# Expert layers: one core's low halves, normalisation and weight splits placed on other engines and units

## The diff under test

POOL makes its half of `gl` in two operations of 512 columns each instead of one of 1,024. In layers 1 to 3 ACT normalises the next step's tokens, with a scale and a bias, where DVE did it. For layer 0 the moments of each token are not taken again: `expert_scale` works out the second deviation from the variance that is known. The first block is normalised, transposed and split while the self attention still runs, and late blocks of the attended tokens go from ACT to DVE. The low parts of the expert weights are made in the second and fourth unit of a step, where it was the third and fourth, and PE waits for them expert by expert, where it waited for all sixteen before step 7.

```diff
+        SCALED = HEAD + 2 * RSTD_STEPS + 4
+        LATE_R = SCALED + NT - HEAD + RSTD_STEPS
+        LATE_SCALED = LATE_R + RSTD_STEPS + 3
+
+        def expert_scale(dve, own, base):
+
+            dve.wait_ge(e_ln, base)
+            dve.scalar_tensor_tensor(vE[:, own], mv3[:, own, 1], 1.0, rs3[:, own], ALU.mult, ALU.mult).then_inc(e_ln, 1)
+            dve.wait_ge(e_ln, base + 1)
+            dve.scalar_tensor_tensor(vE[:, own], vE[:, own], 1.0, rs3[:, own], ALU.mult, ALU.mult).then_inc(e_ln, 1)
+            dve.wait_ge(e_ln, base + 2)
+            inverse_deviation(dve, seed, rsE[:, own], rwE[:, own], rt3[:, own], vE[:, own], e_ln, base + 2)
+            dve.scalar_tensor_tensor(rrE[:, own], rs3[:, own], 1.0, rsE[:, own], ALU.mult, ALU.mult).then_inc(e_ln, 1)
+
+        def normalise_first(dve, n):
+
+            dve.wait_ge(e_ln, SCALED if 4 * n + 4 <= HEAD else LATE_SCALED)
+            wait(dve, d_xT, n)
+            for k in range(4):
+                t = 4 * n + k
+                dve.tensor_scalar(xc[:, k, :], xs[:, t, :], mv3[:, t, 0:1], rrE[:, t:t + 1],
+                                  ALU.subtract, ALU.mult).then_inc(d_x, 1)
+
+        def tokens_high(act, n):
+
+            act.wait_ge(d_xT, n + 1)
+            act.activation(xh[n % 2][:, :], bank[6][:, :], ACT.Copy).then_inc(d_xh, 1)
+
+        def tokens_low(dve, n):
+
+            dve.wait_ge(d_xh, n + 1)
+            dve.tensor_tensor(xl[n % 2][:, :], bank[6][:, :], xh[n % 2][:, :], ALU.subtract).then_inc(d_xl, 1)
...
                                 act.wait_ge(c_s, HEAD + 4)
                                 act.wait_ge(e_ln, HEAD + RSTD_STEPS + 1)
-                                for t in range(8):
+                                for t in range(4):
                                     attended(act, t)
                             if at == (NBLK, 0):
                                 act.activation(warm[:, :], gain[:, 0:1], ACT.Gelu)
+                                for t in range(4, 8):
+                                    attended(act, t)
+                            if at == (NBLK, 1):
+                                tokens_high(act, 0)
                                 high_weights(act, 2)
-                            if at == (NBLK, 1):
-                                for t in range(8, 12):
-                                    attended(act, t)
                             if at == (NBLK, 2):
...
                                 inverse_deviation(dve, seed, rs3[:, a], rw3[:, a], rt3[:, a], mv3[:, a, 1], e_ln, HEAD)
                                 dve.scalar_tensor_tensor(nb3[:, a], mv3[:, a, 0], -1.0, rs3[:, a], ALU.mult, ALU.mult).then_inc(e_ln, 1)
+                            if at == (7, 3):
+                                expert_scale(dve, slice(0, HEAD), HEAD + RSTD_STEPS + 1)
                             if at == (NBLK, 0):
-
-                                dve.wait_ge(d_hs, 8)
-                                for k in range(8):
-                                    dve.bn_stats(st8[:, k, :], hs[:, k, :]).then_inc(d_ln, 1)
-                                dve.wait_ge(d_ln, 8)
-                                for k in range(8):
-                                    dve.bn_aggr(mv8[:, k // 4, k % 4, :], st8[:, k, :]).then_inc(d_ln, 1)
-                            if at == (NBLK, 1):
-                                flat = lambda r: r[:, :, :].rearrange("p i k -> p (i k)")
-                                dve.wait_ge(d_ln, 16)
-                                inverse_deviation(dve, seed, flat(rs8), flat(rw8), flat(rt8),
-                                                  mv8[:, :, :, 1].rearrange("p i k -> p (i k)"), d_ln, 16)
-                                for k in range(4):
-                                    dve.tensor_scalar(xc[:, k, :], hs[:, k, :], mv8[:, 0, k, 0:1], rs8[:, 0, k:k + 1],
-                                                      ALU.subtract, ALU.mult).then_inc(d_x, 1)
-                            if at in ((7, 3), (NBLK, 1)):
-                                le = (7, NBLK).index(at[0])
-                                dve.wait_ge(e_b1, le + 1)
-                                low_weights(dve, le)
-                    def attended_late():
-                        b = slice(HEAD, NT)
-                        done = HEAD + RSTD_STEPS + 1
-                        for t in range(HEAD, NT):
-                            dve.bn_aggr(mv3[:, t, :], st2[:, t, :]).then_inc(e_ln, 1)
-                        dve.wait_ge(e_ln, done + NT - HEAD)
-                        inverse_deviation(dve, seed, rs3[:, b], rw3[:, b], rt3[:, b], mv3[:, b, 1], e_ln, done + NT - HEAD)
-                        dve.scalar_tensor_tensor(nb3[:, b], mv3[:, b, 0], -1.0, rs3[:, b], ALU.mult, ALU.mult).then_inc(e_ln, 1)
-
+                                normalise_first(dve, 0)
+                                for le in range(2):
+                                    dve.wait_ge(e_b1, le + 1)
+                                    low_weights(dve, le)
+                            if at == (NBLK, 2):
+                                tokens_low(dve, 0)
                     blocks(step, prepare)(dve)
-                    dve.wait_ge(c_st, 2 * NT)
-                    attended_late()
...
+                            if at == (NBLK, 1):
+                                pe.wait_ge(d_x, 4)
+                                pe.wait_ge(c_oc, NT)
+                                for k in range(4):
+                                    last = pe.transpose(bank[6][:, k * P:(k + 1) * P], xc[:, k, :], ident[:, :])
+                                last.then_inc(d_xT, 1)
...
                     blocks(step)(pe)
-                    pe.wait_ge(d_x, 4)
-                    pe.wait_ge(c_oc, NT)
-                    for k in range(4):
-                        last = pe.transpose(bank[6][:, k * P:(k + 1) * P], xc[:, k, :], ident[:, :])
-                    last.then_inc(d_xT, 1)
...
-                        if splits and split and e in split_units:
+                        if split and cur and 1 <= cur.n <= (LE - E) // 2 and e in split_units:
                             split(eng, 2 * cur.n + (E - 2 + split_units.index(e)))
...
                 run(0, 0, False)
-                for s in range(1, 1 + SPLITS):
-                    run(0, s, False, splits=True)
-                if ready:
-                    ready()
-                for s in range(1 + SPLITS, NSTEP - 2):
+                for s in range(1, NSTEP - 2):
                     run(0, s, s >= LAST - 1)
...
                             h = FC // 2
                             pool.wait_ge(d_hi, 2 * u.n + 1)
                             wait(pool, d_y, u.n - 1)
-                            pool.tensor_tensor(gl[u.m2][:, 0:h, :], gf[u.m2][:, 0:h, :], gh[u.m2][:, 0:h, :],
-                                               ALU.subtract).then_inc(d_loP, 1)
+                            for c in range(h):
+                                pool.tensor_tensor(gl[u.m2][:, c, :], gf[u.m2][:, c, :], gh[u.m2][:, c, :],
+                                                   ALU.subtract).then_inc(d_loP, 1)
...
+                    def normalise(f):
+
+                        act.wait_ge(d_ln, LNS * (f.n - NBLK) + LNS)
+                        wait(act, d_xT, f.n)
+                        for k in range(4):
+                            act.activation(xc[:, k, :], hs[:, 4 * f.block + k, :], ACT.Identity,
+                                           scale=rs4[f.m2][:, k:k + 1], bias=nb4[f.m2][:, k:k + 1]).then_inc(d_x, 1)
+
...
-                                    wait(act, d_loP, u.n - 1)
+                                    wait(act, d_loP, 2 * u.n - 2)
...
-                        if f and e == 1:
-                            act.wait_ge(d_xT, f.n + 1)
+                        if u and f and e == 0 and f.layer:
+                            normalise(f)
+                        if u and f and e == 1:
                             wait(act, d_h, FC * E * (f.n - 1))
-                            act.activation(xh[f.m2][:, :], tbk[:, :], ACT.Copy).then_inc(d_xh, 1)
-                        if f and e == 1 and not u:
+                            tokens_high(act, f.n)
+                        if not u and f and e == 1:
                             high_weights(act, 3)
-                            for t in range(12, 16):
-                                attended(act, t)
                         at = (u.step.n, e) if u and isinstance(u.step.n, int) else None
                         if at in LATER:
-                            if LATER[at][0] == HEAD:
-                                act.wait_ge(e_ln, HEAD + RSTD_STEPS + 1 + NT - HEAD + RSTD_STEPS + 1)
                             for t in range(*LATER[at]):
...
-                    LATER = {(1, 1): (16, 20), (1, 3): (20, 24), (2, 1): (24, 28), (2, 3): (28, NT)}
+                    LATER = {(0, 3): (8, 12), (1, 3): (12, 16)}
...
-                        base = LNS * f.n - PAIRED
```

(137 more changed lines are left out.)

## The program it belongs to

```python
def _moe_layer(x, rw, rb, g, b, w1, b1, w2, b2):
    logits = jnp.einsum('bsh,he->bse', x, rw) + rb
    probs = jax.nn.softmax(logits, axis=-1)
    vals, idx = jax.lax.top_k(probs, K)                  # K = 2 of E = 4
    vals = vals / vals.sum(axis=-1, keepdims=True)
    mu = x.mean(axis=-1, keepdims=True)
    xc = x - mu
    xhat = xc * jax.lax.rsqrt((xc * xc).mean(axis=-1, keepdims=True) + EPS)
    xe = xhat[None] * g[:, None, None, :] + b[:, None, None, :]
    h = jax.nn.gelu(jnp.einsum('ebsh,ehf->ebsf', xe, w1) + b1[:, None, None, :], approximate=False)
    y = jnp.einsum('ebsf,efh->ebsh', h, w2) + b2[:, None, None, :]
    expert_out = x[None] + y
    comb = jnp.einsum('bsk,bske->bse', vals, jax.nn.one_hot(idx, E, dtype=x.dtype))
    return jnp.einsum('bse,ebsh->bsh', comb, expert_out)
...
x = x + _L0_ffn_ref(_layernorm(x, axis=-1), ...)         # four such layers, H = 128, F = 512
```

## Baseline

| what | before |
|---|---|
| median of 3 runs | 1383.05 us (1374.69 to 1383.26) |
| the profiled execution, its own time | 1380.24 us |
| its span in the profile | 1378.5 us |
| PE busy | 1270.3 us (92%) |
| DVE busy | 1203.2 us (87%) |
| ACT busy | 1128.8 us (82%) |
| POOL busy | 714.0 us (52%) |

### One profiled run, no edit

How to read it: one execution, slowest core, us unless ns; L and a number is a source line. 1 busy time by engine, 2 the same in 40 slices (tenths; PEclk the granted TensorE clock), 3 DMA queues, 4 the chain that set the end, 5 groups by cost and what they waited for, 6 DMA issues and landing times. The chain is left out here.

```text
span 1378.5 us, 41462 instructions
## 1 busy us (share of the span) xinstructions
PE 1270.3 (92%) x15611; PEld 966.0 (70%) x15611; DVE 1203.2 (87%) x3492; ACT 1128.8 (82%) x1931; POOL 714.0 (52%) x559
## 2 busy tenths in 40 slices
PE   5898999999997689997889979999999999999998
PEld 3576778777776578954567657777777777776776
DVE  4799989999998678977899979998999999999986
ACT  3598999999996656766899968888888888888886
POOL 7276777777776864542334333344333344444343
PEclk9999999999998679999999999999999999999999
DMA  5985676676663279820000000000000000000000
GB/s 157 240 217 156 191 184 183 188 189 183 191 183 86 49 198 209 216 53 1 2 2 2 2 1 2 2 2 2 2 2 2 2 2 2 2 10 17 10 17 17
DMA packets 196269, 109.41 MB, mean 79 GB/s; under 512 B 89740, under 2 KB 194028, under 8 KB 196076
## 3 DMA queue, kind: packets, MB, share of 16 engines
q1 hardware_dynamic: 122032, 84.65, 22.1%
q10 hardware_dynamic: 74044, 22.17, 7.3%
HBM read 67.62 MB, written 39.03 MB: 77 GB/s over the span
## 5 line engine op out<-in xcount | busy, mean ns | idle before, releaser
L1649 POOL TENSOR_TENSOR gl<-gf,gh 128x1024 f16<-128x1024 f32 x128 | 290.6, 2270 | 461.7 <-ACT gh L1671 461.7
L1666 ACT ACTIVATE gf<-pair,b1c 128x512 f32<-128x512 f32 x512 | 329.5, 680 | 77.1 <-PE pair L1846 76.9
L1863 PE MATMUL pair<-w2p,gh 128*128 128x128 f16 x4096 | 356.9, 219 | 4.3 <-DVE hs L1745 2.6
L1863 PE MATMUL pair<-w2p,gl 128*128 128x128 f16 x2048 | 349.7, 219 | 0.0
L1846 PE MATMUL pair<-xh,w1p 128*128 128x512 f16 x1024 | 328.3, 382 | 7.3 <-DVE w1p L1046 7.3
L405 POOL TENSOR_TENSOR pl<-p,ph 128x1024 f16<-128x1024 f32 x128 | 273.1, 2134 | 116.0 <-ACT ph L462 115.9
L1863 PEld LDWEIGHTS pair<-w2p,gh 128*128 128x128 f16 x4096 | 317.5, 98 | 20.8 <-DVE hs L1745 3.1
L1671 ACT ACTIVATE gh<-gf 128x1024 f16<-128x1024 f32 x256 | 270.6, 1057 | 23.6 <-ACT gf L1666 0.4
L1731 DVE SCALAR_TENSOR_TENSOR gl<-gf,gh 128x1024 f16<-128x1024 f32 x128 | 164.0, 1281 | 42.0 <-ACT gh L1671 41.5
L1863 PEld LDWEIGHTS pair<-w2p,gl 128*128 128x128 f16 x2048 | 200.3, 98 | 0.0
L1846 PE MATMUL pair<-xl,w1p 128*128 128x512 f16 x512 | 195.7, 382 | 0.0
(11 more groups left out here) (252 smaller groups left out, 2458.0 us busy)
## 6 DMA issues: line engine op xcount, KB each, us to landing
KS<-k_parts_dram SPq DMA_DIRECT2D x64, 384.0 KB, 4.5
k_parts_dram<-kh SPq DMA_DIRECT2D x64, 256.0 KB, 3.3
cx<-in_ctx_dram ACTq DMA_DIRECT2D x30, 512.0 KB, 4.7
k_parts_dram<-kl SPq DMA_DIRECT2D x64, 128.0 KB, 3.6
w1p<-in_L_ffn_w_dram SPq DMA_DIRECT2D x8, 512.0 KB, 6.0
w2p<-in_L_ffn_w_dram SPq DMA_DIRECT2D x8, 512.0 KB, 8.0
QS<-q_parts_dram ACTq DMA_DIRECT2D x128, 24.0 KB
K<-k_parts_dram SPq DMA_DIRECT2D x8, 384.0 KB
```

What stands on the lines that cost most here:

```text
L1649: pool.tensor_tensor(gl[u.m2][:, 0:h, :], gf[u.m2][:, 0:h, :], gh[u.m2][:, 0:h, :], ALU.subtract).then_inc(d_loP, 1)
L1666: act.activation(gf[u.m2][:, c, :], hb[c][:, :], ACT.Gelu, scale=1.0 / WS, bias=b1c[:, u.step.expert(u.e), c]).then_inc(d_g, 1)
L1863: last = pe.matmul(yb[v.m2][:, t * D:(t + 1) * D], g[:, c, t * P:(t + 1) * P], w2p[:, le, part, c, :].rearrange("p a h -> p (a h)"), start ...
```

## On the chip

The edit saved 0.6% of the run time.

The changed kernel takes 1374.25 us (median of 15 runs, 1370.13 to 1378.66), the kernel before 1382.68 us (15 runs beside them). The ratio is 0.994 with a 95% interval of 0.9929 to 0.9951: faster by 8.4 us, where 19 us were forecast. The profiled executions took 1370.13 and 1380.24 us; the first is the fastest of its 15.

The account below looks back on a forecast made before the run. The prediction took PE to bound the kernel in the expert layers, with gains only where PE runs below its rate. Its terms, 9 + 5 + 4 + 3 - 2 = 19 us, took 1383 to 1364 us, range 1351 to 1378.

Parts of the forecast that it names:

- PE bounds the kernel in the expert layers: From 900 to 1150 us: PE is busy for 249.98 of 250 us, with 2,898 matmuls at 11.59 per us.
- the change takes no matmul away, so there I expect nothing: From 900 to 1150 us: no gain; gains come only from stretches where PE runs below 11.59 matmuls per us.
- 2 us for ACT's four operations: Layers 1 to 3: 1.9 us more a step fits ACT, but PE may be held about 0.1 us in some steps.
- Waiting expert by expert: 9 us back.: From 800 to 820 us: 9.9 us are lost, 7.3 of them one wait for low weights; 9 us come back.
- DVE sheds the moments of layer 0: 5 us.: From 660 to 800 us: 8.8 us are lost with DVE busy for 129.5 of 140; 5 us come back.
- DVE sheds four normalisations a step late in the kernel: 4 us.: From 1175 to 1325 us: 5.7 us are lost; DVE sheds four operations of 340 ns a step, 4 us back.
- the earlier first block should save 3: Handover, 620 to 660 us: PE is idle for 11 us, of which the earlier first block saves 3 us.
- POOL's two operations: zero.: POOL's half of `gl`: the two operations cover the same data and PE waits for both, so no gain.
- The strongest way to the other side: Layers 1 to 3: ACT becomes the pace, PE waits 1 us more in each of 24 steps, giving 1388 us.

## Afterwards

### Why it was faster, and by less than half of the forecast

The main cause of the outcome: the change shortens the handover from the self attention to the expert layers and steps 0 to 7 of these (a step is one block of 512 tokens in one layer), where PE had several stops, by some 13 us in the profile. But it adds 0.48 us in every step from 8 to 22, 6.9 us in all, to PE's wait for the low part of the next tokens, because ACT's normalisation of these tokens stands in a place where PE, DVE and ACT wait for each other in a ring over two steps. With only the place changed (behind the third unit's GELU of the step before) the kernel took 1365.46 us, 0.986 of the kernel before beside it, where the changed kernel took 1374.25, 0.994 of the kernel before beside it.

The 1374 us lie inside the range that was given, but no step of the prediction leads there: two gains came out smaller and one loss larger than written.

Point by point:

- **"PE bounds the kernel in the expert layers" from 900 to 1150 us, "the change takes no matmul away, so there I expect nothing", with 2 us for ACT's four operations.** This step failed, in two ways.
  - PE's 249.98 busy us of 250 were taken for PE at its pace. From start to start of its matmuls PE was already held for 0.17 us a step by the low part of the next tokens, and a step took 22.27 us where one without that wait takes 22.09. So the ring of waits set the pace, and whatever lengthens it costs time.
  - The prediction saw that ACT had 3 us idle in a step of 22 us and took 1.9 us of work as fitting. It did not ask where in the step the idle time lies: in the kernel before ACT paused for 0.5, 0.5, 0.3 and 1.0 us before the first to the fourth unit. The new work, 1.63 us, stood behind the first unit's GELU, with only the 0.8 us before the second and third unit to take it up. From the first unit's GELU to the third's low half it was then 16.2 us, where it was 15.9, DVE needed 19.9 us from there, where it was 19.3, as other of its operations were held by POOL, and PE 9.4 us as before to bring ACT its next input. The sum went from 44.5 to 45.5 us for two steps, and steps 8 to 22 from 334.1 to 341.0 us.
  - It was neither ACT's load nor the operations themselves: the same work moved by two units gave 334.1 us again. With the normalisation back on DVE and POOL still in two operations the steps took 337.1 us, so the placing on ACT accounts for 3.9 of the 6.9 us there. Of the other 3.0 us, POOL's two operations alone, put into the kernel before, make 2.0 (336.1 us); what makes the last 1.0 us is open.
- **"Waiting expert by expert: 9 us back."** The mechanism was right, the size was not. The wait of 7.3 us is gone, but making the low parts a unit earlier costs DVE time in steps 1 to 5. With the low weights made in the third and fourth unit again and the one wait put back, steps 6 and 7 took 5.9 us more and steps 0 to 5 took 2.7 us less; the kernel took 1379.37 us, 5 us more. The term is 3 to 5 us, where 9 were forecast.
- **"DVE sheds the moments of layer 0: 5 us."** Steps 0 to 5 went from 146.0 to 142.0 us, and to 139.3 us with the low weights made in the third and fourth unit again: between 4 and 7 us, so about right in size. No run undoes the moments alone, and with POOL back in one operation these steps took 144.1 us, so part of the gain may be POOL's.
- **"DVE sheds four normalisations a step late in the kernel: 4 us."** It failed: steps 23 to 29 went from 161.9 to 161.6 us. What DVE shed there the ring took back; with ACT's normalisation behind the third unit they took 157.1 us.
- **The handover, "the earlier first block should save 3".** Right in kind and about in size: from the end of the last value matmul of the self attention to the first hidden matmul 14.6 us became 10.4, and 10.5 to 10.6 us in every variant of the changed kernel.
- **"POOL's two operations: zero."** Wrong for this kernel: with one operation in place of two it took 1386.41 us, 12 us more, and 23.25 us a step. In the kernel before, the split alone moved the time by less than the noise (1379.7 us, ratio 0.9988 with 0.9968 to 1.0008). The prediction took the split only by its data and not by what a busy POOL does to DVE.
- **The strongest way to the other side** named the right mechanism, PE waiting for the tokens' high and low part, with 1 us a step more where 0.48 us were measured. It was kept as a risk, and its main share should have been in the sum.

What stays open: the median moved by 8.4 us, and the handover and the steps account for 6.4 us of it in the profiled executions. The stages before the handover differ between executions by more than the rest. The last value matmul of the self attention ended at 616.0 and 619.2 us in two kernels that are the same up to there (the kernel before, and the same with POOL's two operations), at 612.4 us in the changed kernel, and at 614.4 to 622.6 us in its variants. So the changed kernel's profiled execution was an early one, and whether the change does anything to the self attention was not tested. For the same reason the steps, which took 13.4 us less with ACT's normalisation behind the third unit than in the changed kernel, and the medians, which differ by 8.8 us, need not agree.

### What to carry to other kernels

Idle time of an engine is worth something only where it lies. Before moving work to an engine "with room", find its pauses in the timeline and put the work directly ahead of one; then add up the ring of waits (engine A's unbroken run, engine B's, engine C's) and compare it with the bound engine's pace over as many steps as the ring spans. Take that pace from the starts of its instructions in a step that waits for nothing, and not from its busy share: a busy share of 100% hid a wait of 0.17 us a step here. If a wait is taken out by reordering an engine's list, look at what that engine was doing in the meantime, and what now stands in front of others.

### What the runs showed of the hardware

- A VectorE operation on 4 columns, of 0.16 us otherwise, lasted until the end of the GpSimd operation that was under way: 1.17 us and 1.08 us beside two GpSimd operations of 512 columns, 2.09 us beside one of 1,024. The sums into `hs`, with one tensor input in PSUM, kept their 340 ns. The count of holds and their lengths go with how GpSimd's work is cut, and which operation is hit goes with where it starts.
- GpSimd is held as well: its operation of 512 columns, 1.16 us otherwise, took 1.55 us in the changed kernel when it came up at 1011.70 us, while VectorE's low half ran from 1011.02 to 1012.24.
- The cut costs GpSimd little: 2.14 us for one operation of 1,024 columns and 2.28 us for two of 512.
- Around a stop of PE of 7 to 8 us the granted clock fell, and stayed down for a while after it. In the kernel before PE stopped from 800.3 to 807.6 us, and the granted clock was at 0.50, 1.2 of 2.4 GHz, from 805.2 to 812.0. In the changed kernel with the one wait put back PE stopped from 792.7 to 800.8 us, and the clock was at 0.50 from 795.7 to 805.7 (0.74 from 795 to 815 us). PE ran its first 4 to 5 us after the stop at the lower level, 2 to 2.5 us lost by an estimate of half of that time. The kernel after has shorter stops near the same place and 0.91 there; with DVE normalising again the longest stop was 3.1 us, and the clock stayed at 1.00.
